# The zeros of the slot scans: from SBUF into two banks of PSUM

### What is the reference?

```python
edge_index = jnp.stack([src, dst])
batch0 = jnp.zeros((6250,), jnp.int32)
x = x + _L0_gnn_ref(_layernorm(x, axis=-1), edge_index, edge_attr_64, L0_gnn_u, batch0, ...)
x = x + _L0_ffn_ref(_layernorm(x, axis=-1)[None], ...)[0]
x = x + _L1_gnn_ref(_layernorm(x, axis=-1), L1_gnn_weight, L1_gnn_gamma, L1_gnn_beta, edge_weight, src, dst)
x = x + _L1_ffn_ref(_layernorm(x, axis=-1)[None], ..., L1_ffn_edge_index)[0]
# inside, three times, with other keys and values:
sums = jax.ops.segment_sum(edge_attr, src, num_segments=n)
out = jax.ops.segment_sum(edge_weight[:, None] * support[edge_src], edge_dst, num_segments=N)
agg = jax.ops.segment_sum(msg, dst, num_segments=M)
```

### Which lines change?

The array of zeros that the scans read as their second operand leaves the SBUF region and lies in PSUM's banks 6 and 7, 1024 columns of 4 bytes a partition. Its one fill and the 200 scans are written as before; only the address of the operand is another.

```diff
@@ -181,7 +181,7 @@
         key = [rX.take(TMAX, dt=I32) for _ in graphs]
         sloti = [rX.take(TMAX, dt=I32) for _ in graphs]
         masks = [rX.take(TMAX) for _ in range(MR)]
-        slotf, zeros = rX.take(TMAX), rX.take(TMAX)
+        slotf = rX.take(TMAX)
 
@@ -312,6 +312,7 @@
         psum = ctx.enter_context(nc.psum_tensor("psum", [P, 8 * 512], F32))[:]
         bank = [psum[:, 512 * n:512 * (n + 1)] for n in range(8)]
         sumbank0, sumbank = psum[:, 512:], psum[:, 6 * 512:]
+        zeros = psum[:, 6 * 512:6 * 512 + TMAX]
         assert TILES <= 7 * PB0 and TILES < 2 * PB
```

### Where does the old version spend its time?

The page is one execution under the profiler, slowest core; times in us unless marked ns, Lnnn a source line. Parts: engine busy times, 40 slices in busy tenths (PEclk is TensorE's granted clock), DMA queues, the critical chain, the costliest instruction groups (busy, mean ns, idle before and its releaser), DMA issues.

```text
span 6144.2 us, 74550 instructions
## 1 busy us (share of the span) xinstructions
PE 3818.4 (62%) x18406; PEld 2718.0 (44%) x18407; DVE 2687.1 (44%) x8082; ACT 1397.1 (23%) x1920; POOL 4467.5 (73%) x4521
## 2 busy tenths in 40 slices
PE   0000000089899999999950555655578888888870
PEld 0000000089755555555530555555455555555550
DVE  8998000044433333333320555555474444444447
ACT  7874000000022222222210000000033434343430
POOL 2888777777777777777777777777777777777770
PEclk9999999955599999999985777787768888989875
DMA  6123222433200000000001333333502112111126
GB/s 241 32 40 103 53 53 53 91 76 78 45 10 6 6 9 5 6 9 6 5 9 23 104 104 105 105 104 104 103 4 26 30 30 30 30 30 30 30 28 220
DMA packets 516272, 334.11 MB, mean 54 GB/s; under 512 B 389400, under 2 KB 439342, under 8 KB 514254
## 3 DMA queue, kind: packets, MB, share of 16 engines
q0 software_dynamic: 157568, 149.16, 12.1%
q1 hardware_dynamic: 311624, 110.08, 7.4%
q10 hardware_dynamic: 46982, 73.94, 3.8%
HBM read 228.14 MB, written 103.89 MB: 54 GB/s over the span
## 4 chain that ended last, share of the span: by engine, by line
POOL 54%; issue 22%; DMA 9%; PE 7%; DVE 4%; SPq 2%; ACT 1%; POOLq 0%; DVEq 0%; ACTq 0%
POOL rec L738 39%; POOL rD L771 9%; POOL rH L760 6%; PE psum L1762 4%; DMA rH<-xl,mring 3%; DMA rD<-gat,mring 2%; PE psum L1829 2%; DMA rD<-rO 2%; DMA rec<-rD,iring 1%; DVE rX L1421 1%; SPq L565 1%; DMA mring<-rec 1%; PE psum L1865 0%; DVE rD L790 0%; DVE rD L792 0%
## 5 line engine op out<-in xcount | busy, mean ns | idle before, releaser
L738 POOL DMA_INDIRECT rec<-pring,iring x1806 | 1739.1, 963 | 561.6 <-issue 561.6
L771 POOL DMA_INDIRECT rD<-gat,mring x1088 | 1034.5, 951 | 357.1 <-issue 345.1
L738 POOL DMA_INDIRECT rec<-rD,iring x782 | 900.4, 1151 | 339.1 <-issue 231.4
L1762 PE MATMUL psum<-rO,rH 128*128 128x128 f32 x3328 | 601.0, 364 | 666.6 <-DMA rH<-xl,mring 629.3
L760 POOL DMA_INDIRECT rH<-xl,mring x832 | 790.7, 950 | 278.3 <-issue 246.7
L1762 PEld LDWEIGHTS psum<-rO,rH 128*128 128x128 f32 x3328 | 581.4, 276 | 686.4 <-issue 269.5
L1177 DVE TENSOR_TENSOR rB<-rB,psum 128x256 f32 x832 | 350.1, 421 | 485.2 <-PE psum L1762 410.7
L1511 ACT ACTIVATE rH<-psum,bnf 128x512 f32<-128x512 f32 x416 | 323.6, 778 | 873.9 <-PE psum L1679 873.9
L1085 DVE SCALAR_TENSOR_TENSOR rX<-psum,gate,rX 128x256 f32 (+1 forms) x416 | 181.1, 479 | 778.6 <-PE psum L1693 773.8
L1829 PE MATMUL psum<-rB,rS 128*128 x832 | 477.0, 713 | 4.5 <-issue 4.4
L1837 PE MATMUL psum<-rS,rH 128*128 128x256 f32 x1664 | 416.9, 407 | 3.0 <-DVE ham L1287 3.0
(11 more groups left out here) (269 smaller groups left out, 4854.6 us busy)
## 6 DMA issues: line engine op xcount, KB each, us to landing
rec<-pring,iring POOLq DMA_INDIRECT x1806
rec<-rB SPq DMA_DIRECT2D x52, 528.0 KB, 15.1
rS<-rec ACTq DMA_DIRECT2D x104, 264.0 KB, 2.8
rB<-experts_out SPq DMA_DIRECT2D x13, 2048.0 KB, 10.9
rD<-in_edge_attr SPq DMA_DIRECT2D x45, 544.0 KB
rD<-gat,mring POOLq DMA_INDIRECT x1088
rH<-xl,mring POOLq DMA_INDIRECT x832, 2.8
experts_out<-ham ACTq DMA_DIRECT2D x52, 256.0 KB, 2.0
```

The lines of the kernel that those rows point to most:

```text
L738: pool.indirect_dma_start(records[n], bass.IndirectOffsetOnAxis(ap=iring[:, s, c:c + 1], axis=0), record, None).then_inc(s_sc[s], 16)
L771: pool.indirect_dma_start(r2[:, s, c * GW:(c + 1) * GW], None, gat_d[:], bass.IndirectOffsetOnAxis(ap=mring[:, s, c * R2:c * R2 + 1], axis ...
L1762: mm = pe.matmul(bank[4 * s + c // 2][:, at:at + P], rows1[:, s * SC + c, k * P:(k + 1) * P], oh[:, s * SC + c, :], start=True, stop=True)
```

### How long did it take before?

| | |
|---|---|
| time, median of 3 runs | 6138.71 us (6136.11 to 6141.01) |
| the profiled execution: its own time | 6145.88 us |
| its span | 6144.2 us |
| busy: PE, PEld, DVE | 3818.4, 2718.0, 2687.1 us |
| busy: ACT, POOL | 1397.1, 4467.5 us |
| mean granted TensorE clock | 0.851 of full speed |

### What did the forecast say?

Bound by GpSimd issuing indirect DMAs one behind the other; of 149 us of stretch under scans and copies, 70 more calls x 1.26 = 88 us would be saved, giving 6051 us, range 6005 to 6105.

### What happened to the run time?

The edit saved 1.6% of the run time.

The changed kernel takes 6042.55 us (median of 4 runs, 6041.42 to 6043.60) against 6138.80 us before (4 runs, 6136.11 to 6141.01): 96 us less, a ratio of 0.984 (95% interval 0.983 to 0.986). The profiled execution took 6041.42 us, its span is 6039.7 us. The profiled execution of the kernel before took 6145.88 us, 7 us over its median, so differences between the two traces come out up to 7 us larger than those between the medians.

A forecast was written before the change was run, and what follows sets the result against it.

The forecast's parts named there:

- That the scans cost by holding another engine, not by their own time: VectorE's scans, off the chain that ended last, stretch GpSimd's scatters from 1.26 to 1.85 us each, 149 us in all.
- That an operand in PSUM frees GpSimd: A scan with its zeros in PSUM no longer holds GpSimd, as with VectorE's 832 adds of SBUF and PSUM arrays.
- That the copy goes on holding: Predicated copies, still reading two SBUF arrays, go on holding GpSimd and keep some of the 149 us.
- The sum: Some 70 more GpSimd calls from 106 to 575 us, at 1.26 us each, save 88 us.
- the middle one: Step from 149 us of stretch to 88: calls of 1.3, 1.4 and near 1.6 us beside short, middle and 1024-wide scans.
- That beside the scans of 1024 columns the copies would keep most of the gain: Beside the 1024-wide scans the copies still stretch GpSimd's calls, to near 1.6 us each.
- That all behind moves up as it is: What follows the first graph's scatters hangs on GpSimd and moves up by the full gain.
- The scans' own slack: VectorE idles for hundreds of microseconds after the last scan starts at 575 us; scans a few per cent longer cost nothing.
- The other side, about 6150 us: Scans hold GpSimd wherever their second array lies and read PSUM longer, so stretches grow; chance of slower 0.03.

### Why was the prediction right?

**The main cause.** GpSimd sets the time of this kernel, with some 4,500 indirect DMAs (the calls) one behind the other. A call that starts while VectorE runs an instruction that reads two arrays from SBUF is held: it ends some 0.86 us after that instruction, instead of 0.96 us after its own start. Before the change both the scan (mask and zeros) and the predicated copy (mask and sums) were such instructions. With the zeros in PSUM the scan is none. From 106 to 575 us, while VectorE scans, 146 of the 155 calls that started within a scan took over 1.0 us before, and 1 of 188 after. GpSimd made 331 calls there instead of 254. At 1.264 us for an undisturbed call (382 in 483 us behind the scans) the 77 more make 97 us, against the 96 us measured (6138.80 to 6042.55 us). With the zeros elsewhere in SBUF the kernel took 6142.19 us, beside 6141.64 us for the kernel before, with 256 calls, so it is leaving SBUF that counts, and not the address.

The 0.86 us are read from the kernel before with this line of VectorE's timeline, the copy whose start ends the scan before it:

```profile
484.61 1.28 DVE L914 COPY_PREDICATED rX<-rX,rB 128x1024 f32<-128x1024 int32 x1
```

The call that started within that scan, at 483.62 us, took 1.85 us and so ended at 485.47, 0.86 us after 484.61.

The scatters of the first graph over the scans' stretch, from 90 to 600 us (count, then minimum, median and maximum in ns, then first and last start in us), before and after:

```profile
L738 POOL DMA_INDIRECT rec<-rD,iring x271: 954/1436/3317, 106.8 to 598.9; - x136
```

```profile
L739 POOL DMA_INDIRECT rec<-rD,iring x349: 954/958/1985, 106.2 to 599.4; - x175
```

The minimum is the same; the median falls from 1436 to 958 ns. A call that starts clear of a holder takes as long as before, which fits calls that are held and not calls with more to do.

**That the scans cost by holding another engine, not by their own time: right.** VectorE's scans took 307.5 us after and 308.2 before. A reader of the groups alone would have found no gain in them.

**That an operand in PSUM frees GpSimd: right.** The prediction took it from VectorE's 832 adds of an SBUF and a PSUM array, beside which the calls keep their mean of 0.95 us. The gathers that run beside these adds are, on the page before:

```profile
L760 POOL DMA_INDIRECT rH<-xl,mring x832 | 790.7, 950 | 278.3 <-issue 246.7
```

The adds are short, 421 ns, so the mean alone is weak evidence; call by call it holds. In the kernel before, 117 calls start within such an add with 0.15 to 0.36 us of it left and take 0.96 us at most, where a hold would have made them 1.01 to 1.22 us. It is the reads that count: with two of three sums written to PSUM and the zeros left in SBUF the kernel took 6141.85 us, and a call within such a scan still took 1.84 us. The Trainium skill, page "SBUF — State Buffer", section "Who interferes with whom", states that a VectorE instruction with two SBUF inputs contends with a GpSimd instruction that reads SBUF, its second input coming through a shared read interface, and that one with at most one SBUF input, outside VectorE's 2-port performance modes, does not. The runs agree with that rule: 1.84 us for a call within a scan with two inputs in SBUF, 0.96 us with one.

**That the copy goes on holding: right.** A call that starts in a copy of 1024 columns still took 1.98 us. With 4 of 5 copies reading their sums from PSUM as well, the kernel took 6005.62 us, 37 us less again (40 if each is taken against its own runs of the kernel before), and the calls beside the scans of 1024 columns went from 108 to 136, of 137 possible.

**The sum: 88 us forecast, 96 measured.** The step that was mis-sized is the middle one. Forecast were 1.3, 1.4 and 1.6 us for each call beside the scans of 646, 782 and 1024 columns, which is 103, 106 and 108 calls. Measured were 134/100 = 1.34, 148/114 = 1.30 and 173/108 = 1.60 us: 3 calls fewer, 8 more, and none; over the whole stretch 77 more calls than before, where some 70 were forecast. The copies of 782 columns cost less than forecast, as this piece of the changed kernel's timeline shows (GpSimd, then VectorE):

```profile
307.89 0.96 POOL L739 DMA_INDIRECT rec<-rD,iring  x1 [0.31 <-issue]
309.16 0.96 POOL L739 DMA_INDIRECT rec<-rD,iring  x1 [0.30 <-issue]
310.42 0.96 POOL L739 DMA_INDIRECT rec<-rD,iring  x1 [0.30 <-issue]
311.68 1.03 POOL L739 DMA_INDIRECT rec<-rD,iring  x1 [0.30 <-issue]
...
308.14 1.04 DVE L915 COPY_PREDICATED rX<-rX,rB 128x782 f32<-128x782 int32 x1
309.13 1.84 DVE L906 TENSOR_TENSOR_SCAN rB<-rX,rE,psum 128x782 f32<-128x782 f32 x1
310.89 1.03 DVE L915 COPY_PREDICATED rX<-rX,rB 128x782 f32<-128x782 int32 x1
```

The call at 307.89 has begun before the copy at 308.14 and runs on beside it, unstretched: only the start of a call meets the hold. The call at 311.68 starts late in a copy and loses 0.07 us. By an estimate from these figures, a call held by a copy ends 0.86 us after it, and with one free call behind it (0.30 + 0.96 + 0.30 us) the next one starts 2.42 us after that copy's end. Scan and copy take 3.42 us at 1024 columns, so that 1.0 us of the next copy is left and is lost; at 782 columns they take 2.67 us where one follows the other at once, and only 0.25 us is left. The timeline bears this out: the 48 calls that start within a copy of 1024 columns take 1.85 us in the median, the 39 that start within one of 782 columns 1.04 us, and 1.40 at most. The forecast's 1.4 us a call was too much for that.

**That beside the scans of 1024 columns the copies would keep most of the gain: right.** The forecast was 1.6 us a call there, and so few more calls. These scans are 38% of the scans' time and gave only 10 of the 77 calls, since a call that a scan lets pass is then caught by the copy behind it. With the zeros of the third graph alone put back into SBUF the kernel took 6059.11 us, 17 us more than with the whole change, not the 36 us that their share of the scans' time would give.

**That all behind moves up as it is: right.** TensorE's first sums of the first graph started at 1154.0 us instead of 1250.5, those of the second at 3260.4 instead of 3358.5. The scans' own slack was real too: they end at some 575 us, and TensorE's sums of the first graph wait for GpSimd until 1154 us.

**The other side, about 6150 us:** it needed scans that hold wherever their second array lies, and longer reads of PSUM. 187 of the 188 calls that start within a scan of the changed kernel take 0.97 us at most, and the scan of 1024 columns takes 2334 ns instead of 2336, so neither was met.

### What carries over to other kernels?

When GpSimd issues DMAs on the path that sets the end, look at the spread of its calls' durations (954/1436/3317 ns here), and lay the long ones beside VectorE's timeline: here nearly all of them end some 0.86 us after the end of a VectorE instruction that reads two arrays from SBUF. Moving one of the two arrays to PSUM cost VectorE nothing (2336 and 2334 ns for the scan of 1024 columns) and freed the other engine. The gain does not follow the time of the instruction that was freed, but where the calls then start. Take the longest holder first and then the next behind it: freeing four of five copies alone gave nothing (6141.85 us), after the scans it gave 37 us.

### What did the runs show of the hardware that was not expected?

- Two cures were far from additive: four of five copies freed alone 0 us, scans freed alone 96 us, both 133 to 136 us (6138.80 or 6141.64 to 6005.62 us). Beside the scans of 1024 columns before, the calls stood in step with VectorE: 1.85, 0.96, 1.85, 0.96 us, two for each scan and copy of 3.42 us. That an unheld copy changes nothing there because the calls are already in step with the ends of scans is read from this pattern (31 of the 40 calls that started within a copy of 1024 columns in the kernel before were not stretched by it); it was not tried by itself.
- One zero in PSUM, read 1024 times with a step of 0, and a result written to PSUM, left the scan of 1024 columns at 2341 ns, against 2336 ns with all in SBUF.
- Two arrays in SBUF are enough to hold a call, but they are not the only case. A cast of one SBUF array into another held one too: it ends at 392.42 us, and the call that starts within it takes 1.26 us and ends 0.84 us after it. This is from the kernel before (GpSimd, then VectorE):

```profile
392.00 1.26 POOL L738 DMA_INDIRECT rec<-rD,iring  x1 [0.30 <-issue]
391.85 0.57 DVE L930 CAST rB<-rX 128x782 int32<-128x782 f32 x1
```

- What was left open: no scan was run with its mask in PSUM and its zeros in SBUF. A hint comes from VectorE's multiply-adds in the dense layers, whose first array is in PSUM and whose second is in SBUF: 14 calls start within one with 0.15 to 0.27 us of it left, and none takes over 0.96 us. Nor does any run show which part of a held call it is that waits.
